# First group's query loads issued from ScalarE's queue, beside the key loads on SyncE's

## What was changed

The loads of one group's stack are moved into a function `load_side(eng, b, g, side)` that takes the issuing engine; side 1 is the keys, side 0 the queries. For group 0 of the first sequence ScalarE issues the six query loads, between `cast_hi(1, 0)` and `copy_proj(1, 1)`, after it has waited for the same stores that SyncE waits for; SyncE issues the nine key loads and goes on with group 1. All query loads now take the two kinds in reversed order (1, 0): the broadcast part before the two-faced one. All other groups' loads stay on SyncE, keys before queries.

```diff
--- before.py
+++ after.py
@@ -308,6 +308,28 @@
         TURNS, NORMS, OUTPUTS = (MB, ST[0]), (EB, SB[1]), (SB[2], ST[1])
         columns = lambda h: slice(2 * P * h, 2 * P * h + 2 * P)
 
+        def load_side(eng, b, g, side):
+
+            heads = slice(GH * g, GH * g + GH)
+            for first, n, position in SLOTS:
+                slots = slice(position[side], position[side] + n)
+                for kind in range(2) if side else (1, 0):
+                    rows = slice(KE * kind + HD * first, KE * kind + HD * (first + n))
+                    if side == 0:
+                        dst = Qst[rows, g, :, :, :].rearrange("p f j n -> p f (j n)")
+                    else:
+                        dst = both_faces(rows, g)
+                    if kind == 0:
+                        src = rows_of[b % 2, side, 0:2, slots, :, heads, :].rearrange("f t r h n -> (t r) f (h n)")
+                    else:
+                        src = rows_of[b % 2, side, 2, slots, :, heads, :].rearrange("t r h n -> (t r) (h n)")
+                        src = src.unsqueeze(1).broadcast_to([HD * n, 2, GH * S])
+                    eng.dma_start(dst, src).then_inc(stacks_in[g], 16)
+                if side == 1:
+                    eng.dma_start(stack(rows, g)[:, PLAIN_AT:FACE].rearrange("p (h n) -> p h n", h=GH),
+                                  rows_of[b % 2, 1, 2, slots, :, heads, P:S - P].rearrange("t r h n -> (t r) h n"))\
+                        .then_inc(stacks_in[g], 16)
+
         def hold(eng, s, value):
 
             if value > 0:
@@ -382,26 +404,9 @@
                     sp.wait_ge(early_stored[1], 32)
                 if b <= 1:
                     sp.wait_ge(early_stored[0], 32 * (b + 1))
-                heads = slice(GH * g, GH * g + GH)
-                for side in (1, 0):
-                    for first, n, position in SLOTS:
-                        slots = slice(position[side], position[side] + n)
-                        for kind in range(2):
-                            rows = slice(KE * kind + HD * first, KE * kind + HD * (first + n))
-                            if side == 0:
-                                dst = Qst[rows, g, :, :, :].rearrange("p f j n -> p f (j n)")
-                            else:
-                                dst = both_faces(rows, g)
-                            if kind == 0:
-                                src = rows_of[b % 2, side, 0:2, slots, :, heads, :].rearrange("f t r h n -> (t r) f (h n)")
-                            else:
-                                src = rows_of[b % 2, side, 2, slots, :, heads, :].rearrange("t r h n -> (t r) (h n)")
-                                src = src.unsqueeze(1).broadcast_to([HD * n, 2, GH * S])
-                            sp.dma_start(dst, src).then_inc(stacks_in[g], 16)
-                        if side == 1:
-                            sp.dma_start(stack(rows, g)[:, PLAIN_AT:FACE].rearrange("p (h n) -> p h n", h=GH),
-                                         rows_of[b % 2, 1, 2, slots, :, heads, P:S - P].rearrange("t r h n -> (t r) h n"))\
-                                .then_inc(stacks_in[g], 16)
+                load_side(sp, b, g, 1)
+                if G:
+                    load_side(sp, b, g, 0)
 
             def copy_ones(g):
                 sp.dma_start(stack(slice(KR, KR + MP), g), stack(slice(KR, KR + MP), 0)).then_inc(ones_set[g], 16)
@@ -796,6 +801,11 @@
             copy_proj(1, 0, MB, proj_early)
             cast_mid(0, 1)
             cast_hi(1, 0, MB)
+            for n in (1, 2):
+                act.wait_ge(parts_stored[n % 2], stored(n))
+            act.wait_ge(early_stored[0], 32)
+            act.wait_ge(early_stored[1], 32)
+            load_side(act, 0, 0, 0)
             copy_proj(1, 1, SB[0], proj_early)
             cast_mid(1, 0)
             cast_hi(1, 1, SB[0])
```

## The computation

```python
scores = jnp.einsum('bhqd,bhkd->bhqk', q, k) * SCALE
decay = jnp.exp(-DECAY * jnp.abs(pos[:, None] - pos[None, :]))
esc = jnp.einsum('bhqd,bhkd->bhqk', eq, ek) * (1.0 / math.sqrt(HD)) * decay
attn = jax.nn.softmax(scores + ENT * esc, axis=-1)
a, p = sigmoid(hs @ amp_w.T + amp_b), tanh(hs @ ph_w.T + ph_b) * math.pi
sup = jnp.einsum('bhsd,hod->bhso', v, mix_w) + mix_b
mixed = v + SUP * a * cos(p) * sup + SUP * a * sin(p) * jnp.roll(sup, 1, axis=-1)
ctx = jnp.einsum('bhqk,bhkd->bhqd', attn, mixed)
x = _layernorm(hs + layernorm(hs + ctx @ Wo.T + bo) * ln_g + ln_b)
x = _layernorm(x + fp8_ffn(x))
```

## The kernel as it stood

| | us |
|---|---|
| median of 2 runs | 408.63 (407.74 to 409.53) |
| the profiled execution | 412.73 |
| its span | 410.9 |
| VectorE busy | 305.7 (74%) |
| TensorE busy (products) | 320.2 (78%) |
| ScalarE busy | 195.2 (47%) |
| GpSimd busy | 201.0 (49%) |

### Profiler output for the unedited kernel

How to read it: one execution, slowest core, us unless ns; L and a number is a source line. 1 busy time by engine, 2 the same in 40 slices (tenths; PEclk the granted TensorE clock), 3 DMA queues, 4 the chain that set the end, 5 groups by cost and what they waited for, 6 DMA issues and landing times. The chain is left out here.

```text
span 410.9 us, 6471 instructions
## 1 busy us (share of the span) xinstructions
PE 320.2 (78%) x2055; PEld 161.3 (39%) x2055; DVE 305.7 (74%) x868; ACT 195.2 (47%) x346; POOL 201.0 (49%) x265
## 2 busy tenths in 40 slices
PE   3936565897999998995979897967797989887801
PEld 1515222443544444452434443523443535433400
DVE  3978687484777877795697876984998868984285
ACT  1234200463575666653546555633564545558511
POOL 1467885432655568466155675571324332642041
PEclk9978555595999999999589999996999989999975
DMA  7269866877276839165936474376755620000000
GB/s 233 62 234 144 127 121 123 236 138 138 63 136 95 163 77 156 53 153 102 165 71 125 91 144 100 114 122 112 114 98 95 121 49 0 4 1 5 26 0 26
DMA packets 31524, 42.50 MB, mean 103 GB/s; under 512 B 6649, under 2 KB 24697, under 8 KB 31481
## 3 DMA queue, kind: packets, MB, share of 16 engines
q1 hardware_dynamic: 29538, 41.69, 51.2%
q10 hardware_dynamic: 1952, 0.40, 0.6%
HBM read 31.10 MB, written 10.49 MB: 101 GB/s over the span
## 5 line engine op out<-in xcount | busy, mean ns | idle before, releaser
L758 ACT ACTIVATE PT<-ST 128x512 f32<-128x512 f32 x248 | 142.4, 599 | 160.9 <-PE ST L532 73.1
L1204 DVE CUSTOM_DVE_ANT_0 sheet<-SB,sheet 128x512 f32<-128x512 f32 x256 | 169.5, 687 | 62.0 <-PE SB L494 33.3
L921 POOL TENSOR_TENSOR Rm<-sheet,mx 128x512 f32<-128x512 f32 x64 | 67.4, 1053 | 106.5 <-DVE mx L1204 80.3
L530 PE MATMUL ST<-id_sb,Rm 128*128 128x128 f32 x248 | 78.7, 317 | 31.2 <-DMA Qst<-mrows 17.5
L494 PE MATMUL SB<-Kst,Qst 96*128 96x256 bf16 (+1 forms) x192 | 66.3, 345 | 9.0 <-DVE mx L1204 8.9
L546 PE MATMUL CB<-PT,Vst 128*32 128x512 f32 x512 | 71.9, 635 | 0.4 <-ACT PT L758 0.4
L496 PE MATMUL SB<-Kst,Qst 96*128 96x256 bf16 (+1 forms) x192 | 65.3, 340 | 0.0
L530 PEld LDWEIGHTS ST<-id_sb,Rm 128*128 128x128 f32 x248 | 36.5, 147 | 61.6 <-ACT PT L758 31.1
L532 PE MATMUL ST<-Qst,Kst 99*128 99x384 bf16 (+2 forms) x186 | 54.9, 295 | 0.0
L535 PE MATMUL ST<-Qst,Kst 99*128 99x128 bf16 (+2 forms) x186 | 51.4, 277 | 0.0
L1194 DVE TENSOR_TENSOR sheet<-EB,fix_sb 128x512 f32<-128x512 f32 x64 | 44.1, 689 | 9.3 <-PE EB L479 4.0
(11 more groups left out here) (210 smaller groups left out, 389.2 us busy)
## 6 DMA issues: line engine op xcount, KB each, us to landing
stacks<-parts SPq DMA_DIRECT2D x16, 384.0 KB, 3.0
Kst<-stacks SPq DMA_DIRECT2D x32, 192.0 KB
Qst<-stacks SPq DMA_DIRECT2D x32, 192.0 KB
Kst<-stacks SPq DMA_DIRECT2D x32, 128.0 KB
Qst<-stacks SPq DMA_DIRECT2D x32, 128.0 KB
Kst<-stacks SPq DMA_DIRECT2D x32, 64.0 KB
Qst<-stacks SPq DMA_DIRECT2D x32, 64.0 KB
stacks<-Rm SPq DMA_DIRECT2D x4, 384.0 KB, 3.6
```

The source lines that it names most:

```text
L530: s = mm(bank[:, tile], Rm[:, rm_slot(b, c, j), t, :], id_sb[:, :], start=True, stop=True, is_transpose=True)
L758: nc.scalar.activation(PT[:, t % 2, j, :], turned_bank(b, c, 4 * t + j)[:, :], ACT.Exp).then_inc(exp_ready, 1)
L921: nc.gpsimd.tensor_tensor(Rm[:, rm_slot(b, c, j), :, :], scored_diag[j % 2], m, ALU.subtract).then_inc(rm_ready, 1)
L1204: v.tensor_tensor_reduce(out=scored(j % 2, t), in0=score_bank(4 * j + t)[:, :], in1=window(t), scale=1.0, scalar=NEG, op0=ALU.add, op1=ALU ...
```

## Forecast, written ahead of the run

The prediction took the loop's start to be bound by the last query load, with loads limited by the DMA engines. Loads -1, VectorE +2.5 and absorbed -1 gave about +0.5 us on 408.6: 409.1 us, range 405.0 to 412.5.

## On the chip

New time over old: 1.007, so slower.

| | before | after |
|---|---|---|
| median, us | 410.49 (406.50 to 415.48, 26 runs) | 413.83 (408.54 to 417.32, 27 runs) |
| ratio to before | | 1.007, 95% interval 1.004 to 1.010 |
| the profiled execution | 412.73 | 414.27 |
| its span | 410.9 | 412.5 |

The change made the kernel slower by 0.7%, some 2.9 us of 410.5. The forecast was +0.5 us.

The account below looks back on a forecast made before the run.

Parts of the forecast that it names:

- Sum: -1 (loads) +2.5 -1 (absorbed): Whole kernel: loads save 1 us, VectorE loses 2.5, TensorE's wait absorbs 1; about +0.5 us on 408.6.
- ScalarE's and GpSimd's work would slide: Before the loop: ScalarE's next copy 5.0 us later, GpSimd's first subtraction of the maxima from 51.46 to about 56.4 us.
- VectorE's third head: First group: VectorE needs GpSimd's subtraction for the third head's scores at 55.01 us; 2.5 us lost there.
- the slide would be mostly absorbed: First group: TensorE's 5.15 us wait for the rows of maxima should absorb most of the loss; counted as -1 us.
- the loop would start up to 2 us sooner: Main loop's start: queries no longer starting 3.6 us late would save an estimated 0 to 2 us.
- The term of -1 us for the loads: Loop's start and the loads there: the saving from earlier loads, entered in the sum as -1 us.
- What a second queue brings to the transfers: Loads of groups 0 and 1: 0 to 2 us saved at the loop's start, as much for group 1's keys.
- a second queue only divides what the engines move: Loads before the loop: DMA engines 0.95 busy at 130 GB/s, so a second queue divides the loads, adding nothing.
- the time would be about 413 us if ScalarE needed 1 us per issue: Rival, ScalarE's six issues: at 1 us each its delay is near 9 us, time about 413; no own chance given.
- two queues would bring the loads some 4 us forward: Rival, groups 0 to 2: loads land some 4 us sooner, TensorE's wait shrinks as much, 404.5 us; no own chance given.
- the wait for the rows in the first group: TensorE's 5.15 us wait for the rows of maxima, until 73.52 us, behind group 2's loads; said to depend on transfers.

## Afterwards

### Why the prediction was wrong

**Main cause: the reversed order of the two kinds of query loads.** It reaches the query loads of all 16 groups, and the loss is in the 15 later ones. With it, the same packets took 219.9 us of each DMA engine's time in the mean of four traces, with the old order 209.7 in four others. The rows of maxima, two transfers of 12 KB that TensorE needs in each group, go behind these loads and come later: in group 10 their first packet started 6.3 to 7.7 us after the issue in the four traces with the old order, and 7.9 to 9.0 us after it in the four with the reversed one. TensorE's waits for them from 100 us on were 12.2 us in the mean with the reversed order and 8.2 with the old. All of the later time lies in three of twelve steps between groups, those in which TensorE waits for the rows: 73.6 us against 69.3. Two kernels that both issue group 0's queries from ScalarE and differ only in which loads are reversed show it in the time: with the order reversed only for the 15 groups on SyncE's queue the kernel took 412.86 us (ratio 1.0155, interval 1.009 to 1.022; six runs), with it reversed only for group 0 408.18 us (1.0012, 0.997 to 1.006), beside 409.46 us before. With the old order throughout and the queries still on ScalarE it was 0.997.

**The step that failed** is the sum itself: it took the change to act around the loop's start and in the first groups alone, and had no term for the order of the kinds, although the diff puts it into every group's loads. "Sum: -1 (loads) +2.5 -1 (absorbed)" gives +0.5 us; the order, left out, is worth some 4 us between groups 3 and 15 (243.1 us with it and 238.8 without, means of four traces each). Measured were +2.9 us (1.007, interval 1.004 to 1.010).

**That ScalarE's and GpSimd's work would slide was right, and its size nearly so.** Forecast was 5.0 us for ScalarE's next copy; it came 5.6 us later, measured from the first key issue, as the six issues took 2.77 us and not 2.28. VectorE's third head came 2.9 us later by the same measure, forecast 2.5.

**That the slide would be mostly absorbed was right, and more than forecast.** A kernel whose only change was that ScalarE was held up at the same place, 4.0 us, took 0.996 of the time before (0.992 to 1.000). One with the query loads on ScalarE and the whole slide, but the old order of the kinds, took 0.997 (0.994 to 1.000), though its loop started 1.6 us later than before. TensorE waits for the rows of maxima behind the loads anyway, and what comes late ahead of that wait is hidden in it. A kernel that took group 0's queries to ScalarE's queue without the slide of the first copy, with the order reversed, was still at 1.0072 (1.003 to 1.012): the slide is not the loss.

**That the loop would start up to 2 us sooner was wrong.** It started 1.7 us later from the first key issue (19.1 against 17.45 us). Before, the last query load ended TensorE's wait; with ScalarE later, VectorE's last value products did, at 48.75 us. A second condition stood close behind the one that the profile named. The term of -1 us for the loads was too large as well: where ScalarE's first copy was not held up and loads ended the wait again, the loop started 17.2 us after the first key issue, 0.3 us sooner than before. The later start of the loop cost nothing in the end.

**What a second queue brings to the transfers was underrated.** The forecast was 0 to 2 us. The loads of groups 0 and 1 and the store behind them were done 33.8, 32.9 and 32.5 us after the first key issue in three traces with one queue, and 27.6 to 31.0 us after it in five with two: 3.7 us sooner in the mean. That is close to the 3.6 us by which the six loads had started late behind the keys, but it was not gained there. In the first 15 us after the first key issue two queues moved no more than one: 133, 125 and 152 GB/s in windows of 5 us before, 137, 127 and 131 after. In the next 10 us they moved more: 120 and 104 GB/s before, 188 and 187 after, and in the mean of three traces with one queue and five with two 122 and 174 GB/s. So the forecast's step that a second queue only divides what the engines move did not hold there; why the rate rose is not shown. The Trainium skill, in "DMA: Bandwidth & Descriptors", section "Issuing engines are not separate DMA queues", says that transfers issued from several engines run on the same 16 DMA engines and interleave, and that only the issue time is saved. The first 15 us agree with it, the 10 us behind them (122 against 174 GB/s) do not.

**The two rivals of the forecast.** That the time would be about 413 us if ScalarE needed 1 us per issue came near the measured 413.83 us by chance: it needed 0.46 us per issue, and its delay was 5.6 us and not 9. That two queues would bring the loads some 4 us forward, and the time to 404.5 us, was right in its first half. But the wait for the rows in the first group shrank from 5.15 to 4.86 us only, and the order of the kinds cost time later.

**The absolute time** lay above the range for one more reason: the forecast stood on a median of two runs, 408.63 us, and over 26 runs that of before is 410.49.

**Left open.** Why the reversed order makes the packets last longer was not found: the bytes and the packets are the same, and the broadcast kind and the two-faced kind only change places. With all loads on SyncE the reversed order alone gave 1.001 (0.997 to 1.005), so that its loss in time is shown only beside the second queue; its trace has the longer packets (217.7 us) and the longer waits (10.2 us) all the same. Nor does the reversed order make every stretch longer: with two queues, groups 0 and 1 and the store were done 27.6 to 29.4 us after the first key issue where the 15 later groups are reversed, and 30.3 and 31.0 us after it where they are not. That the loss in time needs loads brought so far forward is therefore not excluded; the longer packets and waits do not need it, for with all loads on SyncE nothing came forward to speak of (32.9 us). And the 3.2 us by which two queues were ahead at group 3 (94.6 against 97.8 us, means of five and three traces) did not come out in full: with the old order kept in the later groups the time was 0.997 and 1.001.

### What to carry to other kernels

Read a diff for what it touches beyond its headline: here the queue of six loads was the headline, and the order of the loads in 15 other groups was the loss. Where a small transfer on the critical path shares the DMA engines with large loads, look there for what a change to the loads costs: here longer loads came back as a wait for the small transfer, far from the change. A lag in the first groups is no loss until it is followed past the next wait for a transfer: note the same event of each group in both traces and see where the difference stays.

### What was not expected of the hardware

The order of loads of equal bytes, a broadcast source before or after a plain one, changed the packet time of the whole kernel by 4.9% (219.9 against 209.7 us). And two transfers of 12 KB, issued on a queue of their own, took 8.6 to 11.8 us from issue to use (group 10, eight traces) beside the loads of one stack, 1.6 MB in all, on the other queue. Their first packet started only when nearly all of those loads' packets had: 6.3 to 9.0 us after the issue. And two queues moved no more than one in the first 15 us after the first key issue, but 174 GB/s against 122 in the 10 us behind them (means of five and three traces).
